# Embedding of a two-layer kernel: image halves first, small loads on ACT's queue, text norm and projection between the first products

## The chip, the cores and the metric
One core of a Trainium2 chip. The time is the device time of one execution in microseconds, lower is better. The kernel before took 1149.47 us in the median of three runs.

## The reference, cut to what matters
The input are four images x (4, 64, 64, 64: image, channel, height, width) and four texts of 32 ids. The model has an embedding, an attention, a mixture of experts, a retention layer and a second mixture of experts. The change touches the embedding alone; all that follows reads its result h.

```python
y = relu(batchnorm(einsum('oc,bchw->bohw', conv1_w, x) + conv1_b))       # 16 channels
wdyn = einsum('ok,bkhw->bohw', conv2_w, y) + conv2_b                      # 9 weights per pixel
patches = unfold(x)                                                      # 9 shifts (i, j) of the padded image
tok = einsum('bckhw,bkhw->bchw', patches, wdyn).reshape(b, h * w, c)
u, a, c = U_w[pos], A_w[ids], C_w[ids]
for _ in range(3):
    p = softmax(einsum('bsd,btd->bst', a, u), axis=-1)
    u = einsum('bst,bsd->btd', p, c) + u
txt = einsum('bse,de->bsd', layernorm(u) * ln_g + ln_b, W) + b
h = concatenate([tok, txt], axis=1)
```

## The kernel before, in words
The kernel is written engine by engine; each engine's instructions run in the order of its block, and semaphores hold the engines together. The embedding has three strands.

**Dynamic weights.** Two images make a pair. SP loads the pair's images as (image, channel) on 128 partitions (xch for pair 0, xch2 for pair 1, L1425). TensorE's conv(pair) (L1549) multiplies both halves of the heights (r = 0, 1) by w1c (L1558), ACT takes the batch norm and ReLU (yact, L1718), TensorE multiplies by w2c (L1568), ACT adds the bias (wdT, L1724) and issues four stores for each half on its own queue (L1728) to DRAM. SP waits for all eight stores of the pair and loads the nine weights of an image back, one row of heights on each partition (wdyn_load, L1431).

**Text.** All 128 tokens stand on 128 partitions. The ids are clipped on VectorE (L1638) and POOL gathers two tables with them (L1765). VectorE waits for eight text loads and the gathers, then makes two copies (L1645, L1646), and three rounds alternate between TensorE (L1594, L1597, L1603), VectorE (L1651 to L1663) and ACT's exponential (L1738). The norm (L1664 to L1669), POOL's power (L1768), the scaling (L1671 to L1673), a transpose (L1606), its copy (L1675), the projection (L1608) and the bias (L1677) end it, all ahead of the first product.

**Products.** rows holds, for an image, three vertical shifts i of the padded image with the heights on the partitions (6 loads of 528 KB, L1421, in the order i = 0, 1, 2). VectorE's taps multiply a shift (i, j) by its weight (L1679), 128 x 2048 elements each. The nine taps of an image make seven terms; two terms are the sum of two taps (tap, tap into pair_b, sum at L1694):

```python
TERMS = (((1, 0),), ((1, 1),), ((1, 2), (2, 0)), ((2, 1),), ((0, 0), (0, 1)), ((0, 2),), ((2, 2),))
```

TensorE's add_terms(b) (L1571) adds each term into PSUM by a product with the identity, four matmuls for a term (L1583), which the trace shows as eight passes. Five buffers (RING) lie between VectorE and TensorE. After an image's seven terms ACT copies the sum into hid (L1732).

The order of the work is written out by hand. TensorE: conv(0), the text transposes and products, add_terms(0), conv(1), add_terms(1 to 3), then the attention. VectorE: batch-norm columns, ids, the whole text, then the taps of images 0 to 3, then the attention's layer norm. ACT: conv(0), the three exponentials, store(0), conv(1), store(1 to 3). SP: four small loads of weights (L1434), ids, image pair 0, the text's eight small loads (L1439 to L1442), the six row loads of image 0, the wait for the stored weights, the weights of images 0 and 1, the rows of image 1, image pair 1, and small loads of the attention. POOL: constants, the batch norm's power (L1762), the two gathers, the text's power.

Of the kernel before, what the change touches and what calls it, by code (L numbers as in the profile page):

```python
# [20 lines left out]
ALU = mybir.AluOpType  # L21
# [3 lines left out]
P = 128  # L25
B, C, HH, WW = 4, 64, 64, 64
D = 64
# [19 lines left out]
NTERM = len(TERMS)  # L47

# [12 lines left out]
def build(nc, a, out, wd_dram, cb_dram):  # L61
    with ExitStack() as ctx:
# [1354 lines left out]
        def _(sp):  # L1417
            def rows_load(b):
                for i in range(3):
                    for c2 in range(2):  # L1420
                        sp.dma_start(rows[64 * c2:64 * c2 + 64, b % 2, i], A["x_rows"][b, c2, i:i + HH]).then_inc(S("rows_in%d" % (b % 2)), 16)  # L1421

            def xch_load(pair):
                for u in range(2):
                    sp.dma_start((xch, xch2)[pair][64 * u:64 * u + 64, :], A["x"][2 * pair + u].rearrange("c h w -> c (h w)")).then_inc(S("xch_in"), 16)  # L1425
# [118 lines left out]
        def _(pe):  # L1544
# [4 lines left out]
            def conv(pair):  # L1549

                pe.wait_ge(S("xch_in"), 32 * (pair + 1))
                for r in range(2):
                    k = 2 * pair + r
                    if pair:
                        pe.wait_ge(S("y_ready"), k - 1)
                    for j in range(4):
                        n = 4 * r + j
                        mm = pe.matmul(ps[32 * j:32 * j + 32, CONV + r, :], w1c[:, :], (xch, xch2)[pair][:, 512 * n:512 * n + 512], start=True, stop=True,  # L1558
                                       skip_group_check=True)
                    mm.then_inc(S("conv_ready"), 1)  # L1560
                for r in range(2):
                    k = 2 * pair + r
                    pe.wait_ge(S("y_ready"), k + 1)
                    if k >= 1:
                        pe.wait_ge(S("wdt_ready"), k)
                    for j in range(4):
                        q = slice(32 * j, 32 * j + 32)
                        mm = pe.matmul(ps[q, WD, :], w2c[q, :], yact[q, r, :], start=True, stop=True, skip_group_check=True)  # L1568
                    mm.then_inc(S("wd_mm"), 1)

            def add_terms(b):  # L1571
# [14 lines left out]
            conv(0)  # L1586


            t = ps[:, TXB, :]
            pe.wait_ge(S("tx_v"), 1)  # L1590
            pe.transpose(t[0:D, 0:P], tx["a"][:, :], ident[:, :]).then_inc(S("tx_pe"), 1)
# [259 lines left out]
```

## Time and profile before

| | us |
|---|---|
| median of 3 runs (lowest, highest) | 1149.47 (1148.27, 1149.66) |
| the profiled execution's own time | 1147.97 |
| its span, first to last instruction | 1146.1 |
| PE, DVE, ACT, POOL busy | 991.8, 742.1, 439.8, 254.3 |
| mean granted TensorE clock | 0.958 of full speed |

The profile is of one execution. PE is TensorE, PEld its weight load, DVE VectorE, ACT ScalarE, POOL GpSimd, SPq and ACTq the DMA queues of SyncE and ScalarE. L1679 is line 1679 of the kernel. An entry such as "[2.51 <-DVE ring L1679]" says how long the engine had been idle before the instruction and what released it. The timeline merges neighbouring instructions of one line, so that "6.68 DVE ... x3" are three taps from the start named. Times in all views are from the start of the span. The embedding takes the first 152 us of it.

### The profile page before, as it was taken

To read this page: it belongs to the slowest core of one execution; us is meant where nothing else is said; L and a number is where in the kernel's file an instruction comes from. 1 tells how busy PE (TensorE), PEld (TensorE's weight loads), DVE (VectorE), ACT (ScalarE), POOL (GpSimd) and SP (SyncE) were. 2 spreads that over 40 slices of the span, in tenths; PEclk is the share of its full clock that TensorE was granted. 3 is DMA by queue.
4 is the path that set the end of the run, shared out by engine and by line. 5 is a ranking of instruction groups with operands and counts; after the bars stand their busy time and mean duration, and the time that the engine had idled before them with its cause. 6 is when DMAs were issued, how large, how long until landed. Compare 5 with 4: busy or idle time off the path is not lost. (4 is left out here: it accounts for less than half of the span.)

```text
span 1146.1 us, 18059 instructions
## 1 busy us (share of the span) xinstructions
PE 991.8 (87%) x7193; PEld 591.2 (52%) x7193; DVE 742.1 (65%) x1368; ACT 439.8 (38%) x640; POOL 254.3 (22%) x174
## 2 busy tenths in 40 slices
PE   2689967599999988999998799999659999999996
PEld 0234445377777754545453477777524444444443
DVE  1799869644444557676767488887546666676652
ACT  1010035323333344454544232322126665565653
POOL 1000024134444351000001144443402212221100
PEclk9799989899999999999999899999769999999998
DMA  8876030000000000000000000010045555585554
GB/s 186 196 160 132 0 87 1 0 4 1 1 1 1 1 28 1 1 1 1 1 1 1 14 29 15 29 29 15 1 112 114 119 129 128 126 183 125 127 122 105
DMA packets 42180, 66.70 MB, mean 58 GB/s; under 512 B 30801, under 2 KB 32817, under 8 KB 40305
## 3 DMA queue, kind: packets, MB, share of 16 engines
q1 hardware_dynamic: 41600, 64.89, 25.3%
q8 instruction: 58, 0.95, 0.4%
q10 hardware_dynamic: 432, 0.59, 0.2%
q14 instruction: 26, 0.21, 0.1%
q0 software_dynamic: 64, 0.07, 0.0%
HBM read 60.14 MB, written 5.36 MB: 57 GB/s over the span
## 5 line engine op out<-in xcount | busy, mean ns | idle before, releaser
L417 POOL TENSOR_TENSOR ln_rs<-ln_ve,nhalf 128x12 f32<-128x12 f32 x44 | 101.4, 2304 | 326.3 <-DVE ln_ve L374 227.8
L1308 ACT ACTIVATE hc<-ps 128x768 f32<-128x768 f32 x176 | 133.0, 807 | 80.5 <-PE ps L611 80.3
L611 PE MATMUL ps<-zc,gw1x 64*64 64x384 f32 x1408 | 133.0, 493 | 9.5 <-DVE zc L1044 9.5
L1044 DVE SCALAR_TENSOR_TENSOR zc<-ztm,cS 128x768 f32<-128x768 f32 x88 | 99.3, 1143 | 47.8 <-DMA cS<-router_weights 45.1
L622 PE MATMUL ps<-hc,gw 64*64 64x384 f32 x1408 | 129.2, 482 | 0.0
L993 DVE TENSOR_TENSOR hc<-hact,ps 128x768 f32<-128x768 f32 x88 | 83.8, 952 | 55.3 <-PE ps L547 34.2
L1583 PE MATMUL ps<-ring,ident 128*128 128x512 f32 x224 | 99.1, 603 | 5.5 <-DVE ring L1679 2.5
L848 DVE TENSOR_TENSOR zs<-sig,ps 128x768 f32<-128x768 f32 x44 | 42.0, 954 | 93.8 <-PE ps L315 90.2
L1274 ACT ACTIVATE hact<-ps,fb 128x768 f32<-128x768 f32 x88 | 74.4, 897 | 53.5 <-PE ps L537 53.5
L622 PEld LDWEIGHTS ps<-hc,gw 64*64 64x64 f32 x1408 | 53.7, 133 | 59.8 <-issue 55.7
L611 PEld LDWEIGHTS ps<-zc,gw1x 64*64 64x64 f32 x1408 | 50.1, 134 | 61.5 <-issue 59.6
L442 POOL TENSOR_TENSOR lnbuf<-hid,ln_mean 128x768 f32<-128x768 f32 x22 | 33.0, 1502 | 209.4 <-DVE ln_mean L430 209.4
L1583 PEld LDWEIGHTS ps<-ring,ident 128*128 128x128 f32 x224 | 43.0, 194 | 61.0 <-issue 52.6
L1395 POOL TENSOR_TENSOR rot<-rA,rB 128x512 f32<-128x512 f32 x33 | 47.8, 1449 | 104.0 <-DVE rB L1102 104.0
L315 PE MATMUL ps<-ztH,wmH 128*128 128x384 f32 x176 | 64.8, 368 | 4.9 <-DVE wmL L840 4.9
L556 PE MATMUL ps<-hc,fw 128*64 128x384 f32 x352 | 67.6, 505 | 0.3 <-DVE hc L993 0.3
L537 PE MATMUL ps<-ztm,fw 64*128 64x384 f32 x352 | 64.0, 483 | 0.7 <-DVEq L878 0.7
L1193 ACT ACTIVATE sig<-ps,bgc 128x768 f32<-128x768 f32 x44 | 39.7, 902 | 63.1 <-PE ps L301 60.9
L1679 DVE TENSOR_TENSOR ring<-rows,wdyn 128x2048 f32<-128x2048 f32 x28 | 62.6, 2284 | 1.2 <-PE ps L1583 1.1
L315 PE MATMUL ps<-ztL,wmH 128*128 128x384 f32 x176 | 60.0, 341 | 0.0
L315 PE MATMUL ps<-ztH,wmL 128*128 128x384 f32 x176 | 59.5, 338 | 0.0
L413 ACT ACTIVATE lnbuf<-lnbuf 128x768 f32<-128x768 f32 x44 | 37.0, 840 | 43.6 <-DVE lnbuf L367 27.1
(227 smaller groups left out, 1717.8 us busy)
## 6 DMA issues: line engine op xcount, KB each, us to landing
cS<-router_weights SPq DMA_DIRECT2D x88, 384.0 KB, 8.9
rows<-in_x_rows_dram SPq DMA_DIRECT2D x24, 528.0 KB, 11.7
tabc<-in_tables_dram SPq DMA_DIRECT2D x11, 384.0 KB, 3.1
out_dram<-hid SPq DMA_DIRECT2D x8, 384.0 KB, 10.8
xch<-in_x_dram SPq DMA_DIRECT2D x2, 1024.0 KB, 10.4
lnbuf<-in_x_dram SPq DMA_DIRECT2D x2, 1024.0 KB, 21.9
wdyn<-dynamic_weights SPq DMA_DIRECT2D x8, 144.0 KB, 3.2
out_dram<-hid SPq DMA_DIRECT2D x4, 256.0 KB, 3.7
```

Source lines behind the costliest of these rows:

```text
L315: mm = pe.matmul(ps[:, 2 + 2 * (k % 2) + h, 0:TW], w[:, 2 * i + h, pair, P * mc:P * mc + P], z[:, g, pair, :], start=(n == 0), stop=(n == 5))
L417: p.tensor_tensor(ln_rs[:, par], ln_ve[:, par], nhalf[:, :], ALU.pow).then_inc(S(ph + "rs_ready"), 1)
L537: mm = pe.matmul(ps[:, 2 * (u % 2) + h, 0:TW], fw1[half[h], P * e:P * e + P], ztm[half[h], par, c, :], start=True, stop=True)
L556: mm = pe.matmul(ps[half[h], 6, 0:TW], fw2[:, e, :], hc[:, u % 4, h, :], start=False, stop=(e == 3), skip_group_check=True)
L611: mm = pe.matmul(ps[half[f], 2 * (u % 2) + h, 0:TW], gw1x[half[h], P * e + 64 * f:P * e + 64 * f + 64], zc[half[h], k, :], start=True, sto ...
L622: mm = pe.matmul(ps[half[h], ZX + r, 0:TW], gw2[half[r], e, :], hc[half[r], u % 4, h, :], start=(e == 0), stop=(e == 7), skip_group_check= ...
L993: v.tensor_tensor(hc[:, u % 4], hact[:, u % 4], ps[:, 4:6, 0:TW], ALU.mult).then_inc(S("mhc_ready"), 1)
L1044: v.scalar_tensor_tensor(zc[:, k:k + 2, :], ztm[:, par, q // 4, :].unsqueeze(1).to_broadcast([P, 2, TW]), 1.0, cS[:, q // 4, e:e + 2, :], ...
L1274: s.activation(hact[:, u % 4], ps[:, b:b + 2, 0:TW], ACT.Gelu, bias=fb1[:, e:e + 1]).then_inc(S("mh_act"), 1)
L1308: s.activation(hc[:, u % 4], ps[:, b:b + 2, 0:TW], ACT.Relu).then_inc(S("xh_act"), 1)
L1583: mm = pe.matmul(ps[:, base + q, :], ident[:, :], ring[:, k % RING, 8 * q:8 * q + 8, :], start=(n == 0), stop=(n == NTERM - 1))
L1679: return v.tensor_tensor(buf, rows[:, u, i, :, j:j + WW], wdyn[:, u, 3 * i + j, :].unsqueeze(1).to_broadcast([P, CP, WW]), ALU.mult)
```

## The change
SP keeps w1c, loads pair 0 in two halves of the heights (xch_half), each with a semaphore of its own, and then image 0's rows in the order i = 1, 2, 0. ids, the batch-norm columns, w2c, w2b and the eight text loads go to ACT's queue, at the head of ACT's block. Of the eight stores of pair 0, SP issues the last two, after a wait for wdT. The convolution is cut into conv_first and conv_second for each half; TensorE does the half 0, the first text round, the half 1, the other two text rounds. VectorE clips the ids before the batch-norm columns and POOL gathers before the batch norm's power. VectorE waits for each shift i of the rows by itself. The text's norm is placed after image 0's term 0, its scaling after term 1, the copy of the turned text (text_turn) between term 2's two taps and the bias (text_bias) ahead of term 2's sum; TensorE's transpose and projection (text_out) stand ahead of its products of term 2. ACT runs one exponential of 128x1 at its start, before its wait for the batch norm. The body of conv, here conv_first and conv_second, is unchanged but for the waits; so is that of text_norm, which holds L1664 to L1669.

```diff
 TERMS = (((1, 0),), ((1, 1),), ((1, 2), (2, 0)), ((2, 1),), ((0, 0), (0, 1)), ((0, 2),), ((2, 2),))
 NTERM = len(TERMS)
+ROWS = (1, 2, 0)
...
             def rows_load(b):
-                for i in range(3):
+                for i in ROWS:
...
+                        sp.dma_start(rows[64 * c2:64 * c2 + 64, b % 2, i], A["x_rows"][b, c2, i:i + HH]).then_inc(S("rows_in%d%d" % (b % 2, i)), 16)
+            def xch_half(r):
+                for u in range(2):
+                    n = slice(2048 * r, 2048 * r + 2048)
+                    sp.dma_start(xch[64 * u:64 * u + 64, n], A["x"][u].rearrange("c h w -> c (h w)")[:, n]).then_inc(S("xch_half%d" % r), 16)
...
-            for dst, src in ((w1c, "conv1_blocks"), (w2c, "conv2_blocks"), (bnv[:, 0:5], "bn_columns"), (w2b, "conv2_column")):
-                sp.dma_start(dst[:, :], A[src]).then_inc(S("embw_in"), 16)
-            sp.dma_start(ids[:, :], A["x_txt"].rearrange("b (s o) -> (b s) o", o=1)).then_inc(S("ids_in"), 16)
-            xch_load(0)
-            for b in range(B):
-                sp.dma_start(tx["u"][TXT * b:TXT * b + TXT, :], A["L0_txt_U_w"][0:TXT, :]).then_inc(S("txt_in"), 16)
-            for dst, src in (("g", "L0_txt_ln_g"), ("b", "L0_txt_ln_b"), ("ob", "L0_txt_b")):
-                sp.dma_start(tx[dst][:, :], A[src].partition_broadcast(P)).then_inc(S("txt_in"), 16)
-            sp.dma_start(tx["wT"][:, :], A["txt_WT"]).then_inc(S("txt_in"), 16)
+            sp.dma_start(w1c[:, :], A["conv1_blocks"]).then_inc(S("embw_in"), 16)
+            xch_half(0)
+            xch_half(1)
             rows_load(0)
+            sp.wait_ge(S("wdt_ready"), 2)
+            for j in range(2, 4):
+                h0 = 8 * (4 + j)
+                sp.dma_start(wd_dram[0, :, h0:h0 + 8, :].rearrange("k h w -> k (h w)"), wdT[32 * j:32 * j + 2 * KK, 1, :]).then_inc(S("wd_stored"), 16)
             wdyn_load(0)
             wdyn_load(1)
             rows_load(1)
...
+            def conv_first(pair, r):
...
+                if pair:
+                    pe.wait_ge(S("xch_in"), 32)
+                    pe.wait_ge(S("y_ready"), k - 1)
+                else:
+                    pe.wait_ge(S("xch_half%d" % r), 32)
...
+            def conv_second(pair, r):
...
             def add_terms(b):
...
+                    if b == 0 and n == 2:
+                        text_out()
                     pe.wait_ge(S("term_ready"), k + 1)
                     for q in range(4):
...
-            conv(0)
...
+            def text_out():
+                pe.wait_ge(S("tx_v"), 15)
+                pe.transpose(t[0:D, 0:P], tx["z"][:, :], ident[:, :]).then_inc(S("tx_pe"), 1)
+                pe.wait_ge(S("tx_v"), 16)
+                pe.matmul(t[:, 128:192], tx["zT"][:, :], tx["wT"][:, :], start=True, stop=True).then_inc(S("tx_pe"), 1)
+            conv_first(0, 0)
+            conv_second(0, 0)
+            pe.wait_ge(S("tx_v"), 1)
+            pe.transpose(t[0:D, 0:P], tx["a"][:, :], ident[:, :]).then_inc(S("tx_pe"), 1)
+            text_round(0)
+            conv_first(0, 1)
+            conv_second(0, 1)
+            text_round(1)
+            text_round(2)
             add_terms(0)
-            conv(1)
+            conv_first(1, 0)
+            conv_first(1, 1)
+            conv_second(1, 0)
+            conv_second(1, 1)
             for b in range(1, B):
                 add_terms(b)
...
             link(v.memset(hid[:, :, NT - 1, :], 0.0))
+            v.wait_ge(S("ids_in"), 16)
+            v.tensor_scalar(idc[:, 0:1], ids[:, :], 0, A["L0_txt_A_w"].shape[0] - 1, ALU.max, ALU.min).then_inc(S("small_ready"), 1)
...
-            v.wait_ge(S("ids_in"), 16)
-            v.tensor_scalar(idc[:, 0:1], ids[:, :], 0, A["L0_txt_A_w"].shape[0] - 1, ALU.max, ALU.min).then_inc(S("small_ready"), 1)
...
-            v.wait_ge(S("root_ready"), 2)
-            link(v.tensor_scalar(tx["z"][:, :], tx["u"][:, :], tx["m"][:, 5:6], None, ALU.mult))
-            link(v.tensor_tensor(tx["z"][:, :], tx["z"][:, :], tx["g"][:, :], ALU.mult))
-            v.tensor_tensor(tx["z"][:, :], tx["z"][:, :], tx["b"][:, :], ALU.add).then_inc(S("tx_v"), 1)
-            v.wait_ge(S("tx_pe"), 11)
-            v.tensor_copy(tx["zT"][:, :], T[0:D, 0:P]).then_inc(S("tx_v"), 1)
-            v.wait_ge(S("tx_pe"), 12)
-            v.tensor_tensor(tx["o"][:, :], T[:, 128:192], tx["ob"][:, :], ALU.add).then_inc(S("txt_done"), 1)
...
+            def text_norm():
...
+            def text_scale():
+                v.wait_ge(S("root_ready"), 2)
+                link(v.tensor_scalar(tx["z"][:, :], tx["u"][:, :], tx["m"][:, 5:6], None, ALU.mult))
+                link(v.tensor_tensor(tx["z"][:, :], tx["z"][:, :], tx["g"][:, :], ALU.mult))
+                v.tensor_tensor(tx["z"][:, :], tx["z"][:, :], tx["b"][:, :], ALU.add).then_inc(S("tx_v"), 1)
+            def text_turn():
+                v.wait_ge(S("tx_pe"), 11)
+                v.tensor_copy(tx["zT"][:, :], T[0:D, 0:P]).then_inc(S("tx_v"), 1)
+            def text_bias():
+                v.wait_ge(S("tx_pe"), 12)
+                v.tensor_tensor(tx["o"][:, :], T[:, 128:192], tx["ob"][:, :], ALU.add).then_inc(S("txt_done"), 1)
+            def tap(b, buf, i, j):
+                if (i, j) in ((1, 0), (2, 0), (0, 0)):
+                    v.wait_ge(S("rows_in%d%d" % (b % 2, i)), 32 * (b // 2 + 1))
+                return v.tensor_tensor(buf, rows[:, b % 2, i, :, j:j + WW], wdyn[:, b % 2, 3 * i + j, :].unsqueeze(1).to_broadcast([P, CP, WW]), ALU.mult)
...
             for b in range(B):
-                u = b % 2
-                v.wait_ge(S("rows_in%d" % u), 16 * 6 * (b // 2 + 1))
-                v.wait_ge(S("wd_in%d" % u), 32 * (b // 2 + 1))
+                v.wait_ge(S("wd_in%d" % (b % 2)), 32 * (b // 2 + 1))
...
-                    term = tap(ring[:, k % RING], u, *taps[0])
+                    term = tap(b, ring[:, k % RING], *taps[0])
                     if len(taps) == 2:
                         link(term)
-                        link(tap(pair_b[:, :, :], u, *taps[1]))
+                        if k == 2:
+                            text_turn()
+                        link(tap(b, pair_b[:, :, :], *taps[1]))
+                        if k == 2:
+                            text_bias()
                         term = v.tensor_tensor(ring[:, k % RING], ring[:, k % RING], pair_b[:, :, :], ALU.add)
                     term.then_inc(S("term_ready"), 1)
+                    if k == 0:
+                        text_norm()
+                    if k == 1:
+                        text_scale()
...
+            s.dma_start(ids[:, :], A["x_txt"].rearrange("b (s o) -> (b s) o", o=1)).then_inc(S("ids_in"), 16)
+            for dst, src in ((bnv[:, 0:5], "bn_columns"), (w2c, "conv2_blocks"), (w2b, "conv2_column")):
+                s.dma_start(dst[:, :], A[src]).then_inc(S("embw_in"), 16)
+            for b in range(B):
+                s.dma_start(tx["u"][TXT * b:TXT * b + TXT, :], A["L0_txt_U_w"][0:TXT, :]).then_inc(S("txt_in"), 16)
+            for dst, src in (("g", "L0_txt_ln_g"), ("b", "L0_txt_ln_b"), ("ob", "L0_txt_b")):
+                s.dma_start(tx[dst][:, :], A[src].partition_broadcast(P)).then_inc(S("txt_in"), 16)
+            s.dma_start(tx["wT"][:, :], A["txt_WT"]).then_inc(S("txt_in"), 16)
             s.wait_ge(S("v_set"), 2)
+            s.activation(tx["m"][:, 6:7], nhalf[:, 0:1], ACT.Exp)
             s.wait_ge(S("bn_ready"), 1)
...
+            def conv_w(pair, r):
...
+                s.activation(wdT[:, r, :], ps[:, 6, :], ACT.Identity, bias=w2b[:, 0:1]).then_inc(S("wdt_ready"), 1)
+                s.wait_ge(S("wdt_ready"), k + 1)
+                for j in range(2 if k == 1 else 4):
+                    h0 = 8 * (4 * r + j)
+                    s.dma_start(wd_dram[pair, :, h0:h0 + 8, :].rearrange("k h w -> k (h w)"), wdT[32 * j:32 * j + 2 * KK, r, :]).then_inc(S("wd_stored"), 16)
...
-            conv(0)
-            for r in range(3):
+            def text_exp(r):
                 s.wait_ge(S("tx_v"), 4 + 4 * r)
                 s.activation(tx["s"][:, :], tx["s"][:, :], ACT.Exp, accum_out=tx["m"][:, 1:2]).then_inc(S("tx_e"), 1)
+            conv_y(0, 0)
+            conv_w(0, 0)
+            text_exp(0)
+            conv_y(0, 1)
+            conv_w(0, 1)
+            text_exp(1)
+            text_exp(2)
             store(0)
-            conv(1)
+            conv_y(1, 0)
+            conv_y(1, 1)
+            conv_w(1, 0)
+            conv_w(1, 1)
             for b in range(1, B):
                 store(b)
...
             p.wait_ge(S("small_ready"), 1)
-            p.tensor_tensor(bnv[:, 6:7], bnv[:, 5:6], bnv[:, 9:10], ALU.pow).then_inc(S("root_ready"), 1)
-            p.wait_ge(S("small_ready"), 2)
             for n, k in (("a", "A"), ("c", "C")):
                 p.indirect_dma_start(out=tx[n][:, :], out_offset=None, in_=A["L0_txt_%s_w" % k],
                                      in_offset=bass.IndirectOffsetOnAxis(ap=idc[:, 0:1], axis=0)).then_inc(S("gath_in"), 16)
+            p.wait_ge(S("small_ready"), 2)
+            p.tensor_tensor(bnv[:, 6:7], bnv[:, 5:6], bnv[:, 9:10], ALU.pow).then_inc(S("root_ready"), 1)
             p.wait_ge(S("tx_v"), 14)
             p.tensor_tensor(tx["m"][:, 5:6], tx["m"][:, 4:5], nhalf[:, 0:1], ALU.pow).then_inc(S("root_ready"), 1)
             once = link = chain(p, "pool_step")
```

## Rows read from the trace of the kernel before

**Rows 1.** Groups by line, 0 to 170 us: count, busy us, mean ns, idle before.
```profile
L1583 PE MATMUL ps<-ring,ident 128*128 128x512 f32 x224 | 99.1, 603 | 5.5 <-DVE ring L1679 2.5 <-DVE ring L1694 1.9 <-ACT wdT L1724 1.1
```

**Rows 2.** Busy times by stretch: length, PE, PEld, DVE, ACT, POOL; clock, DMA share, GB/s.
```profile
78.00:150.00 72.00, 72.00 (x168) 31.58 (x167) 60.79 (x28) 3.76 (x2) 0.00 (x0) 1.00 0.31 66
```

**Rows 3.** Timeline, the products: start us, us, engine, line, what, idle before.
```profile
40.02 6.68 DVE L1679 TENSOR_TENSOR ring<-rows,wdyn 128x2048 f32<-128x2048 f32 x3
...
42.35 16.19 PE L1583 MATMUL ps<-ring,ident 128*128 128x512 f32 x32 [2.51 <-DVE ring L1679]
...
60.47 1.98 PE L1583 MATMUL ps<-ring,ident 128*128 128x512 f32 x4 [1.92 <-DVE ring L1694]
...
152.20 0.95 DVE L364 TENSOR_REDUCE ln_sum<-hid 128x12 f32<-128x768 f32 x1 [11.87 <-ACT hid L1732]
```

**Rows 4.** Timeline, the text on VectorE and TensorE.
```profile
19.15 0.20 DVE L1645 COPY tx_o<-tx_u 128x64 f32<-128x64 f32 x1 [12.99 <-DMA tx_wT<-in_txt_WT_dram]
...
24.70 0.30 PE L1591 MATMUL ps<-ident,tx_a 128*64 128x128 f32 x1
...
25.38 0.30 PE L1594 MATMUL ps<-ident,tx_u 128*64 128x128 f32 x1 [0.38 <-DVE tx_aT L1648]
...
28.90 0.30 PE L1594 MATMUL ps<-ident,tx_u 128*64 128x128 f32 x1 [0.35 <-DVE tx_u L1661]
...
31.33 0.44 PE L1603 MATMUL ps<-tx_c,tx_p 32*32 32x64 f32 x8 [1.43 <-DVE tx_p L1658]
...
32.12 0.42 PE L1594 MATMUL ps<-ident,tx_u 128*64 128x128 f32 x1 [0.34 <-DVE tx_u L1661]
...
35.43 0.22 DVE L1664 TENSOR_REDUCE tx_m<-tx_u 128x1 f32<-128x64 f32 x1
...
37.53 0.25 DVE L1671 TENSOR_SCALAR tx_z<-tx_u,tx_m 128x64 f32<-128x64 f32 x1 [0.70 <-POOL tx_m L1768]
...
38.81 0.28 DVE L1675 COPY tx_zT<-ps 64x128 f32<-64x128 f32 x1 [0.51 <-PE ps L1606]
...
39.88 0.22 DVE L1677 TENSOR_TENSOR tx_o<-ps,tx_ob 128x64 f32<-128x64 f32 x1 [0.78 <-PE ps L1608]
```

**Rows 5.** Timeline, the dynamic weights of pair 0.
```profile
16.98 3.64 PE L1558 MATMUL ps<-xch,w1c 128*32 128x512 f32 x16 [16.98 <-DMA xch<-in_x_dram]
...
19.05 1.28 ACT L1718 ACT_TABLE_LOAD   x1 [19.05 <-PE ps L1558]
...
23.60 1.60 ACTq L1728 DMA_DIRECT2D dynamic_weights<-wdT  x4
...
33.10 2.69 SPq L1431 DMA_DIRECT2D wdyn<-dynamic_weights  x4
```

**Rows 6.** DMA issues at 0.8, 9.8, 10.4, 11.7, 34.0 us; last column us to landing.
```profile
w1c<-in_conv_blocks_dram SPq DMA_DIRECT2D x1, 16.0 KB, 1.8
...
rows<-in_x_rows_dram SPq DMA_DIRECT2D x1, 528.0 KB, 14.8
...
rows<-in_x_rows_dram SPq DMA_DIRECT2D x1, 528.0 KB, 16.6
...
rows<-in_x_rows_dram SPq DMA_DIRECT2D x1, 528.0 KB, 20.1
...
wdyn<-dynamic_weights SPq DMA_DIRECT2D x1, 144.0 KB, 3.1
```

**Rows 7.** DMA queues, 23.6 to 29, then 29 to 32: packets, MB, share (q1 SP, q10 ACT).
```profile
q1 hardware_dynamic: 177, 1.22, 103.1%
...
q10 hardware_dynamic: 214, 0.29, 29.9%
```

**Rows 8.** Timeline, SP's issues of the images and of image 0's rows.
```profile
3.13 1.19 SPq L1425 DMA_DIRECT2D xch<-in_x_dram  x2
...
8.50 3.79 SPq L1421 DMA_DIRECT2D rows<-in_x_rows_dram  x6
```

**Rows 9.** Busy times by stretch, 46 to 47 us; columns as in rows 2.
```profile
46.00:47.00 1.00, 1.00 (x4) 0.49 (x3) 0.97 (x2) 0.00 (x0) 0.00 (x0) 0.86 0.97 194
```

More of the change, by code:

```diff
@@ L1547, in _ @@
             pe.wait_ge(const_ready, 1)
[L1549 to L1569, printed above, removed]
+            def conv_first(pair, r):
+                k = 2 * pair + r
+                if pair:
[3 more added lines that the diff above has]
+                    pe.wait_ge(S("xch_half%d" % r), 32)
+                for j in range(4):
+                    n = 4 * r + j
+                    mm = pe.matmul(ps[32 * j:32 * j + 32, CONV + r, :], w1c[:, :], (xch, xch2)[pair][:, 512 * n:512 * n + 512], start=True, stop=True,
+                                   skip_group_check=True)
+                mm.then_inc(S("conv_ready"), 1)
+            def conv_second(pair, r):
+                k = 2 * pair + r
+                pe.wait_ge(S("y_ready"), k + 1)
+                if k >= 1:
+                    pe.wait_ge(S("wdt_ready"), k)
+                for j in range(4):
+                    q = slice(32 * j, 32 * j + 32)
+                    mm = pe.matmul(ps[q, WD, :], w2c[q, :], yact[q, r, :], start=True, stop=True, skip_group_check=True)
+                mm.then_inc(S("wd_mm"), 1)
             def add_terms(b):
@@ L1584, in add_terms, with text_round @@
                     mm.then_inc(S("term_used"), 1)
[L1586 removed]
             t = ps[:, TXB, :]
[L1590 to L1592 removed]
+            def text_round(r):
                 pe.wait_ge(S("tx_v"), 2 + 4 * r)
@@ L1708, in _ @@
+            s.dma_start(tx["wT"][:, :], A["txt_WT"]).then_inc(S("txt_in"), 16)
             s.wait_ge(S("v_set"), 2)
+            s.activation(tx["m"][:, 6:7], nhalf[:, 0:1], ACT.Exp)
             s.wait_ge(S("bn_ready"), 1)
-            def conv(pair):
-                for r in range(2):
-                    k = 2 * pair + r
-                    s.wait_ge(S("conv_ready"), k + 1)
-                    if pair:
-                        s.wait_ge(S("wd_mm"), k - 1)
-                    s.activation(yact[:, r, :], ps[:, 4 + r, :], ACT.Relu, bias=bnv[:, 8:9], scale=bnv[:, 7:8]).then_inc(S("y_ready"), 1)
-                for r in range(2):
-                    k = 2 * pair + r
-                    s.wait_ge(S("wd_mm"), k + 1)
-                    if pair:
-                        s.wait_ge(S("wd_stored"), 16 * 8)
-                    s.activation(wdT[:, r, :], ps[:, 6, :], ACT.Identity, bias=w2b[:, 0:1]).then_inc(S("wdt_ready"), 1)
-                    s.wait_ge(S("wdt_ready"), k + 1)
-                    for j in range(4):
-                        h0 = 8 * (4 * r + j)
-                        s.dma_start(wd_dram[pair, :, h0:h0 + 8, :].rearrange("k h w -> k (h w)"), wdT[32 * j:32 * j + 2 * KK, r, :]).then_inc(S("wd_stored"), 16)
@@ new lines, in conv_y @@
+            def conv_y(pair, r):
+                k = 2 * pair + r
+                s.wait_ge(S("conv_ready"), k + 1)
+                if pair:
+                    s.wait_ge(S("wd_mm"), k - 1)
+                s.activation(yact[:, r, :], ps[:, 4 + r, :], ACT.Relu, bias=bnv[:, 8:9], scale=bnv[:, 7:8]).then_inc(S("y_ready"), 1)
+            def conv_w(pair, r):
+                k = 2 * pair + r
+                s.wait_ge(S("wd_mm"), k + 1)
+                if pair:
+                    s.wait_ge(S("wd_stored"), 16 * 8)
+                s.activation(wdT[:, r, :], ps[:, 6, :], ACT.Identity, bias=w2b[:, 0:1]).then_inc(S("wdt_ready"), 1)
[3 more added lines that the diff above has]
+                    s.dma_start(wd_dram[pair, :, h0:h0 + 8, :].rearrange("k h w -> k (h w)"), wdT[32 * j:32 * j + 2 * KK, r, :]).then_inc(S("wd_stored"), 16)
```

22 lines of the change are left out of this document (7 added, 15 removed).

## The prediction, made before the change was built
> **What bounds the kernel now.** I began with the groups by line of the first 170 us, because the change touches the embedding alone and what follows waits for its end. The largest group there is TensorE's 224 identity products of line 1583, 99.1 us [rows 1]. The busy times by stretch then show TensorE without a pause from 78 to 150 us while VectorE has 60.8 of the 72 us [rows 2]: the last part of the embedding is TensorE's, not VectorE's. The timeline says where that begins. VectorE starts the first product at 40.02; TensorE gets term 0 at 42.35; the last time that it waits for a term is at 60.47, for image 0's term 4 (counted from 0), the second that is a sum of two products (line 1694) [rows 3]. From there each term takes 8 passes of 0.43 us (99.1 us hold some slower ones), 3.4 us, while VectorE's single terms take 2.3. So what counts is when term 4 of image 0 is ready; a later term 4 moves the end of the embedding (VectorE's layer norm starts at 152.20) by as much.
>
> Before 40.02 there are three chains. The text chain: VectorE waits for the last text load until 19.15; the first transpose is behind both halves of the convolution on TensorE, at 24.70; the three rounds are over at 35.43, norm and projection at 40.02 [rows 4]. The dynamic weights: the image is there at 16.98, ACT issues the stores from 23.60, and SP can load them back only at 33.10 [rows 5]. The second of image 0's two loads starts 0.65 later and lands in 3.1 us [rows 6], so they are there at 36.85. Third, the rows of image 0 land up to 31.8 (issued at 11.7, 20.1 to landing [rows 6]). So the text holds the start up by 3.2 us, and no more; that is what moving it can give at most if nothing else moves.
>
> **The queues.** Between 23.6 and 29 us eight stores are being issued on ACT's queue, and in that stretch not one of its packets moves: all 177 are SP's. ACT's come between 29 and 32, when SP's rows end [rows 7]. I read this as one line in order of issue, whichever engine issues. By the Trainium skill, page "DMA: Bandwidth & Descriptors", section "Queues, rings and completion order", each DMA engine takes turns between its queues packet by packet; by that rule these stores would have moved at once. The row goes the other way. I keep the rule as a rival below.
>
> **The change, part by part.**
> - Image halves first. The image's first issue moves from 3.13 [rows 8] to behind one small load on SP, 1.25 (one place of 0.47 after 0.78): the whole stream of 5.3 MB is 1.9 us earlier. The rows' last load then lands at 31.8 - 1.9 = 29.9.
> - Small loads on ACT. This is the dear part. Before, all text loads were issued ahead of the rows. Now SP issues w1c, four half images of 0.6 us and from 3.65 on a row load each 0.63 us [rows 8], while ACT issues twelve loads, the text's weights last. ACT's stores took 0.40 each with the gap [rows 5], SP's larger loads 0.63. I take 0.45, nearer to ACT's own; the last starts at 0.8 + 11 x 0.45 = 5.8. The fourth row load starts at 5.55. So four row loads, 2.2 MB, are ahead of it. The fourth was issued at 10.4 and took 16.6 [rows 6, 8]: 27.0, less 1.9 gives 25.1, and I take 25.3 for the text. At 0.40 three are ahead: 9.8 + 14.8 - 1.9 = 22.7. At 0.63, or if the issues have to wait for room, all six: 30.1. The ids land at about 2.6 (a small load: 1.8 [rows 6]), so the two gathers are issued at about 3.5 and 5 and are no later than the text.
> - Convolution by halves. With T for the text's landing: the first round's transposes start at T + 1.2 (24.70 less the two copies' 0.5 stands for T, the next transpose follows 0.7 later by the same operations), and a round takes 28.90 to 32.12, 3.2; its last product ends 2.9 after its start [rows 4]. So TensorE turns to the second half at T + 4.1. The first half of the convolution took from 16.98 to its stores' issue at 23.60; without ACT's 1.28 for the table load that is 5.3 [rows 5]: its stores can be issued at T + 9.4. Stores on two queues, two issues each: 0.6 to the second, 1.8 to land as the small load of w1c did [rows 6]: T + 11.9 (below it, nothing; above it 3.1, the landing of a load of 144 KB). Two loads back, 0.65 + 3.1 and the waits: **first product at T + 15.8**. The text's rounds 2 and 3 start at T + 8.7 and end at T + 15.1, so they are hidden by 0.7. With T = 25.3: 41.1, against 40.02.
> - Early table load. It was 1.28 us on the weights' way, which ended at a store that waited for the rows. Now it is ahead of the first half, which lands at about 9; hidden, 0. Without cover it would be 1.3.
> - Batch-norm columns behind the ids. Their five short operations and POOL's power are hidden by the image's landing, 0. If w2b lands with the image, up to 2.
> - Rows in the order of use, a wait each. The third pair is needed last, but all six are there before T + 15.8: 0.
> - Norm and projection between the products. From 35.43 to 40.02 is 4.6, less VectorE's waits of 0.70, 0.51 and 0.78 [rows 4]: 2.6, and four joints of 0.06: 2.9 us more on VectorE before term 4. And a new wait: text_turn stands between term 2's two taps and waits for a transpose that stands on TensorE behind the passes of terms 0 and 1. VectorE is there 9.2 after its first tap (three taps of 2.3, norm 1.45, scale 0.8). TensorE starts 2.33 after it [rows 3]. At 46.1 its granted clock went from 0.5 to 1 (0.86 in the mean of 46 to 47) [rows 9], 3.8 after the first pass; by then 4.5 passes of 0.85, the other 11.5 at 0.43, then 0.4 for the transpose: 2.3 + 3.8 + 4.9 + 0.4 = 11.4. VectorE stands for 2.2, with all queued behind: the pair's tap, the sum, terms 3 and 4. At full clock throughout it would be 0.7; at half throughout 7. I take 2.2, since before the products TensorE has the same short text products as in the rows. Sum: 2.9 + 2.2 = **5.1**.
> - SP issues the last two stores, and its loads for images 1 to 3 move with the first product. Image 1's last row load is issued 6 after the first load of the weights (six issues of 0.63 behind 2.69 [rows 5, 8]), so 2.2 after the first product; with the longest landing, 20.1, that is 22.3, and it is needed 30.3 after it: 0.
>
> **Sum.** Start 41.1 - 40.0 = +1.1, between the products +5.1: +6.2. The profiled execution took 1147.97 around its span of 1146.1 and would take 1154.2; it was 1.5 under the median of the runs, 1149.47, so I name 1155.7. A measurement of this kernel can tell about 0.2%, 2.3 us.
>
> **The rivals.**
> 1. Text behind all six row loads (T = 30.1, first product 45.9): +5.9 + 5.1 = +11.0, 1160.5. For it: twelve issues more compete with SP's. Against: the pace of ACT's stores.
> 2. ACT's loads take turns with SP's packet by packet, so the text lands before 18.3 (above it, T + 15.8 would be the later). Then only SP's own two stores hold up, behind the rows in SP's queue: landed at 29.9 + 0.3, two loads and the waits 3.9: first product at 34.1, -5.9 + 5.1 = -0.8, 1148.7: no change. Against: [rows 7]. This is what the rule of the Trainium skill named above would do here.
> 3. Faster: the same turns, and TensorE comes to text_turn's transpose ahead of VectorE (the products find it at full clock), so that the place between the products costs its operations alone: -5.9 + 2.9 = -3.0, 1146.5. It decides from a first product under 34.8. Against: TensorE has nothing to do in the 4 us before it.
> 4. ACT issues quickly or takes turns with SP in its favour, two row loads ahead: row loads land 2.4 apart, so T = 22.7 - 2.4 = 20.3, first product 36.1, -3.9 + 5.1 = +1.2, 1150.7. If the change does not do what it says (small loads do not go ahead of anything), that is my forecast.
>
> **How the numbers follow.** Forecast 0.50 (three to five row loads ahead, +3.6 to +8.4); rival 1 0.12; rival 2 0.16; rival 3 0.11; rival 4 0.11. The range reaches from rival 2's 1148.7, a little rounded down, to rival 1's 1160.5 and leaves out rival 3. Slower: forecast and rival 1 and a little of 4, 0.65; same: rival 2 and most of 4, 0.23; faster 0.12.
>
> **What would show it.** VectorE's first text copy near 25 and not before 19; ACT's queue with few packets before the rows' third pair; first tap near 41; a wait of VectorE for TensorE of some 2 us ahead of the copy tx_zT; term 4 some 25.5 after the first tap instead of 20.4. It is wrong if the text loads land before 19, or if TensorE still waits for terms after image 0's term 4, for then the end would not follow it one for one.

## The result, and the profile after

The changed kernel took 1161.87 us in the median of 4 runs (1161.78 to 1162.15), the kernel before 1149.57 in 4 runs beside them (1148.27 to 1150.56): ratio 1.0108, interval 1.0091 to 1.0126, 12.3 us slower. I had named 1155.7 with a range up to 1160.5, so the result lies outside. The profiled execution took 1162.15 around a span of 1160.3.

The timeline of the changed kernel, in the columns of [rows 3] to [rows 5]:

```profile
7.71 1.28 ACT L1757 ACT_TABLE_LOAD   x1 [7.71 <-issue]
...
9.42 1.93 PE L1562 MATMUL ps<-xch,w1c 128*32 128x512 f32 x8 [9.42 <-DMA w2b<-in_conv_column_dram]
...
29.98 0.20 DVE L1663 COPY tx_o<-tx_u 128x64 f32<-128x64 f32 x1 [18.80 <-DMA tx_wT<-in_txt_WT_dram]
...
39.73 0.67 SPq L1446 DMA_DIRECT2D dynamic_weights<-wdT  x2
...
41.95 2.69 SPq L1437 DMA_DIRECT2D wdyn<-dynamic_weights  x4
...
45.88 2.29 DVE L1713 TENSOR_TENSOR ring<-rows,wdyn 128x2048 f32<-128x2048 f32 x1 [0.38 <-DMA wdyn<-dynamic_weights]
...
48.23 9.83 PE L1591 MATMUL ps<-ring,ident 128*128 128x512 f32 x16 [3.01 <-DVE ring L1713]
...
49.40 2.28 DVE L1713 TENSOR_TENSOR ring<-rows,wdyn 128x2048 f32<-128x2048 f32 x1
49.56 2.54 POOL L1828 TENSOR_TENSOR tx_m<-tx_m,nhalf 128x1 f32<-128x1 f32 x1 [39.15 <-DVE tx_m L1690]
...
52.14 0.25 DVE L1695 TENSOR_SCALAR tx_z<-tx_u,tx_m 128x64 f32<-128x64 f32 x1 [0.45 <-POOL tx_m L1828]
...
57.89 0.27 PE L1614 MATMUL ps<-ident,tx_z 128*64 128x128 f32 x1
58.27 0.28 DVE L1702 COPY tx_zT<-ps 64x128 f32<-64x128 f32 x1 [3.16 <-PE ps L1614]
...
72.18 4.49 DVE L1713 TENSOR_TENSOR ring<-rows,wdyn 128x2048 f32<-128x2048 f32 x2
...
164.04 0.95 DVE L365 TENSOR_REDUCE ln_sum<-hid 128x12 f32<-128x768 f32 x1 [11.86 <-ACT hid L1782]
```

Four times carry the story. The text lands at 29.98 (before 19.15 [rows 4]; 25.3 predicted). The first product starts at 45.88 (before 40.02 [rows 3]), 15.9 after the text. Term 4 is ready at 72.3, where VectorE goes on to the next taps, 26.4 after the first product; before it was 20.4 after it (TensorE's 60.47 [rows 3] less 0.06). The layer norm starts at 164.04 against 152.20: +11.84, of which 5.86 are the later start and 5.99 lie between the products. The profiled executions differ by 14.2; the 2.3 that the embedding doesn't hold come later. The medians differ by 12.3 only, and I don't explain the rest.

What bounds the embedding held: TensorE from image 0's term 4 on. The group of the identity products and the busy times of the stretch that answers to 78 to 150 us (columns as in [rows 1, 2]):

```profile
L1591 PE MATMUL ps<-ring,ident 128*128 128x512 f32 x224 | 101.8, 617 | 8.3 <-DVE ring L1730 4.2 <-DVE ring L1713 3.0 <-ACT wdT L1774 1.0
```

```profile
48.00:54.00 6.00, 5.77 (x7) 2.47 (x8) 5.30 (x12) 0.00 (x0) 2.54 (x1) 1.00 1.00 214
...
90.00:162.00 72.00, 71.95 (x168) 31.54 (x166) 60.65 (x28) 3.77 (x3) 0.00 (x0) 1.00 0.31 66
```

From 90 to 162 us it is the same picture as [rows 2]: TensorE full, 168 passes in 72 us, VectorE with time to spare. The idle time before the identity products grew from 5.5 [rows 1] to 8.3.

Where the text's 30 us come from is in the view of the DMA queues. Landings of the changed kernel's loads (issued at 2.21, 2.69 to 4.50, 5.13, 5.76, 6.40, 7.07 and 6.9 us; last column us to landing), then packets by queue from 14 to 16 us (q1 SP, q10 ACT):

```profile
w2b<-in_conv_column_dram ACTq DMA_DIRECT2D x1, 0.5 KB, 7.2
...
tx_u<-in_L_txt_U_w_dram ACTq DMA_DIRECT2D x4, 8.0 KB, 11.2
...
tx_g<-in_L_txt_ln_g_dram ACTq DMA_DIRECT2D x1, 32.0 KB, 16.7
...
tx_b<-in_L_txt_ln_b_dram ACTq DMA_DIRECT2D x1, 32.0 KB, 20.8
...
tx_ob<-in_L_txt_b_dram ACTq DMA_DIRECT2D x1, 32.0 KB, 23.2
tx_wT<-in_txt_WT_dram ACTq DMA_DIRECT2D x1, 16.0 KB, 22.9
...
rows<-in_x_rows_dram SPq DMA_DIRECT2D x1, 528.0 KB, 22.8
...
q1 hardware_dynamic: 66, 0.42, 98.8%
q10 hardware_dynamic: 65, 0.01, 5.7%
```

66 packets of SP's and 65 of ACT's in the same 2 us, but 0.42 MB against 0.01. The queues take turns packet by packet. The same view counts 81 packets under 512 bytes: ACT's 65, and 16 of SP's 66; SP's other 50 hold the 0.42 MB, 8 KB each. A text load of 128 rows is 8 packets of 256 bytes on each of 16 engines, and the view counts one small packet more for each engine and load (a load of 16 rows shows 32 packets, see q_probe3 below). 65 packets in 2 us are 4 on each engine, so nine take some 4.4 us for 32 KB. The landings say the same: tx_g at 21.8, tx_b at 26.6, 4.7 apart. SP's stream isn't slowed by it: its last row load landed at 6.9 + 22.8 = 29.7, where the prediction had 29.9. This is the turn-taking that the Trainium skill gives (page "DMA: Bandwidth & Descriptors", section "Queues, rings and completion order"), and here the trace agrees with it. My rival 2 had drawn the wrong time from that rule: it let a small load go through at once, where it is as slow as its count of packets.

### The profile page after: what moved, and what is told of

Read it like the earlier page. It is cut to its first block and busy times, and to the rows that moved or that the text cites. A ratio compares the mean times of both kernels' runs of the same rounds, so it can differ in the third digit from the quotient of the medians.

```text
span 1160.3 us, 18071 instructions
## 1 busy us (share of the span) xinstructions
PE 996.9 (86%) x7193; PEld 592.6 (51%) x7193; DVE 741.1 (64%) x1368; ACT 440.2 (38%) x641; POOL 256.2 (22%) x174
## 5 line engine op out<-in xcount | busy, mean ns | idle before, releaser
L1591 PE MATMUL ps<-ring,ident 128*128 128x512 f32 x224 | 101.8, 617 | 8.3 <-DVE ring L1730 4.2
```

What stands on the lines that cost most here:

```text
L1591: mm = pe.matmul(ps[:, base + q, :], ident[:, :], ring[:, k % RING, 8 * q:8 * q + 8, :], start=(n == 0), stop=(n == NTERM - 1))
```

## The experiments

Theory A, the prediction's: packets move in the order of issue, so what counts is how many row loads are ahead. Theory B: turns, packet by packet. The table gives, from each kernel's trace, the text's landing (VectorE's first copy), the first product, and the layer norm's start, then the median and the ratio to the kernel before on the same chip.

| kernel | text | first product | layer norm | median | ratio (interval) |
|---|---|---|---|---|---|
| before | 19.15 | 40.02 | 152.20 | 1148.7 to 1149.7 | |
| after | 29.98 | 45.88 | 164.04 | 1161.87 | 1.0108 (1.0091, 1.0126) |
| e_split_wait | 19.05 | 35.04 | 152.85 | 1151.67 | 1.0017 (1.0007, 1.0027) |
| e_text_on_sp | 16.99 | 34.40 | 152.56 | 1151.03 | 1.0008 (0.9997, 1.0020) |
| e_norm_before | 29.18 | 49.29 | 161.46 | 1159.59 | 1.0098 (1.0076, 1.0121) |
| e_text_sp_norm | 16.98 | 37.10 | 149.27 | 1146.94 | 0.9980 (0.9967, 0.9993) |
| e_turn_late | 16.62 | 34.54 | 149.36 | 1147.36 | 0.9985 (0.9972, 0.9999) |
| e_late_issue | 27.49 | 43.49 | 162.24 | 1161.05, one run | |
| v_slack | 16.98 | 34.69 | 147.05 | 1145.39 | 0.9969 (0.9957, 0.9982) |
| v_weights_first | 16.74 | 30.21 | 145.06 | 1140.60 | 0.9929 (0.9906, 0.9952) |
| v_weights_first_5 | 16.84 | 29.65 | 143.11 | 1141.61 | 0.9929 (0.9913, 0.9945) |
| v_weights_first_b | 16.54 | 29.67 | 143.73 | 1141.40 | 0.9921 (0.9903, 0.9939) |

**A probe in the kernel before** (q_probe): two unused loads on ACT's queue after the first half of the convolution.

```diff
+ if k == 0:
+     s.dma_start(probe[0:16, 0, :], A["L0_txt_U_w"][0:16, :]).then_inc(S("probe_in"), 16)
+     s.dma_start(probe[:, 1, :], A["L0_txt_U_w"][0:P, :]).then_inc(S("probe_in"), 16)
```

> The kernel before with two extra small loads from DRAM into a buffer of their own, issued on ACT's queue at about 19 us, while SP's row loads (all issued by 12.3) are still moving until about 31: one of 16 rows of 256 B, one of 128 rows. Theory of one line in order of issue: neither moves before the rows are through, both land at 31 or later, with the stores. Theory of turns, one packet of ACT's queue for one of SP's: the first lands near 21.5, the second (8 packets on each engine, a turn of about 0.6 us each) near 25. If they land early and the stores of the same queue still wait until 29, the stores' wait has a reason of its own.

Issued at 19.56 and 19.99. Their landings, then the packets of 26 to 27 us:

```profile
probe<-in_L_txt_U_w_dram ACTq DMA_DIRECT2D x1, 32.0 KB, 12.0
probe<-in_L_txt_U_w_dram ACTq DMA_DIRECT2D x1, 4.0 KB, 8.4
...
q1 hardware_dynamic: 32, 0.23, 98.4%
q10 hardware_dynamic: 32, 0.00, 4.9%
```

32 to 32: turns, beside rows still under way. But the load of 16 rows, one for each engine, took 8.4, and ACT's first packets came only some 6 us after the issue. One run took 1151.92; its first product came at 42.65, 2.6 later than before, with ACT's two issues ahead of its batch norm.

**Three small loads** (q_probe3): loads of 16 rows at three times.

```diff
+ s.dma_start(probe[0:16, 0, :], A["L0_txt_U_w"][0:16, :]).then_inc(S("probe_in"), 16)
+ s.wait_ge(S("xch_in"), 32)
+ s.dma_start(probe[0:16, 1, :], A["L0_txt_U_w"][0:16, :]).then_inc(S("probe_in"), 16)
...
+ if k == 1:
+     s.dma_start(probe[0:16, 2, :], A["L0_txt_U_w"][0:16, :]).then_inc(S("probe_in"), 16)
```

> The kernel before with three extra loads of 16 rows of 256 B (one packet on each engine) into a buffer of their own on ACT's queue: at about 6, 17 and 21 us, all while SP has more queued than has moved. In the first probe the loads of 19.6 and 20.0 moved from 26 on, packet by packet in turn with SP's. Theory of a line of some 6 to 7 us that every packet goes through, which the queues fill in turns: each of the three lands 7 to 9 us after its issue (14, 25, 29). One line in order of issue for everything: the second and third land only with the end of the rows, 31 or later. Turns without a line: each lands within 3 us.

Issued at 6.20, 16.47 and 20.28; then the packets of 22 to 24 and of 26 to 28 us:

```profile
probe<-in_L_txt_U_w_dram ACTq DMA_DIRECT2D x1, 4.0 KB, 9.8
...
probe<-in_L_txt_U_w_dram ACTq DMA_DIRECT2D x1, 4.0 KB, 8.0
...
probe<-in_L_txt_U_w_dram ACTq DMA_DIRECT2D x1, 4.0 KB, 8.1
...
q1 hardware_dynamic: 67, 0.43, 98.5%
q10 hardware_dynamic: 32, 0.00, 2.8%
...
q1 hardware_dynamic: 62, 0.45, 104.4%
q10 hardware_dynamic: 32, 0.00, 2.6%
```

All row loads had been issued by 12.3, and the last landed after 31. The second and third probe were issued after them and landed at 24.5 and 28.4, ahead of them. That refutes A. Turns alone don't explain 8 us for so few packets, though: with much queued on SP, the first packets on ACT's idle queue moved some 6 us after the issue in all four probes. The mechanism of this delay stays open. It gives [rows 7] a second reading, which I hold for the right one: stores issued from 23.60 that move only from 29 were in this delay, not behind the rows. One run took 1148.60, no slower than the kernel before.

**Text split in two waits** (e_split_wait): the projection's weights ahead of the norm's three loads, which are waited for only at the scaling.

```diff
- v.wait_ge(S("txt_in"), 16 * 8)
+ v.wait_ge(S("txt_in"), 16 * 5)
...
  v.wait_ge(S("root_ready"), 2)
+ v.wait_ge(S("txt_late"), 48)
...
+ s.dma_start(tx["wT"][:, :], A["txt_WT"]).then_inc(S("txt_in"), 16)
  for dst, src in (("g", "L0_txt_ln_g"), ("b", "L0_txt_ln_b"), ("ob", "L0_txt_b")):
-     s.dma_start(tx[dst][:, :], A[src].partition_broadcast(P)).then_inc(S("txt_in"), 16)
+     s.dma_start(tx[dst][:, :], A[src].partition_broadcast(P)).then_inc(S("txt_late"), 16)
- s.dma_start(tx["wT"][:, :], A["txt_WT"]).then_inc(S("txt_in"), 16)
```

> The changed kernel with the text weights wT issued on ACT's queue right behind the four loads of u, and the three broadcast loads (g, b, ob) last, waited for only at text_scale. Line in order of issue: wT, issued at 5.1, is behind three row loads and lands near 22, as tx_g did in the changed kernel; the first product is at 22 + 15.9 = 38. Turns: wT has 4 packets on each engine behind u's last (14 us), lands near 17; the first product is held by SP's two stores behind the rows and comes at 34. Either way the end follows the first product one for one: about 8 us (line) or 12 us (turns) under the changed kernel's 1161.9.

The weights, issued at 5.12, landed at 19.0, between the 17 said for turns and the 22 said for the line; by the number alone this run doesn't decide. They are 10.9 earlier than in the changed kernel, with the issue 1.95 earlier: the three broadcast loads, whose packets filled the time from 17 (the last of tx_u) to 29.6 (tx_ob) there, are no longer ahead of them. The first product came 15.99 after it, as T + 15.8 says. The kernel stays 2 us above the one before, though its first product is 5 earlier: that is the price of the norm between the products, below. All loads are still on ACT's queue here, so most of the loss is got back by the order on that queue and a wait for the five loads that the rounds need.

**Text on SP's queue** (e_text_on_sp): the eight loads between the image halves and the rows.

```diff
  xch_half(1)
+ for b in range(B):
+     sp.dma_start(tx["u"][TXT * b:TXT * b + TXT, :], A["L0_txt_U_w"][0:TXT, :]).then_inc(S("txt_in"), 16)
+ for dst, src in (("g", "L0_txt_ln_g"), ("b", "L0_txt_ln_b"), ("ob", "L0_txt_b")):
+     sp.dma_start(tx[dst][:, :], A[src].partition_broadcast(P)).then_inc(S("txt_in"), 16)
+ sp.dma_start(tx["wT"][:, :], A["txt_WT"]).then_inc(S("txt_in"), 16)
  rows_load(0)
```

> The changed kernel with the eight text loads back on SP, between the second image half and the rows. Both theories: text at 19.1 - 1.9 = 17.2, first product no longer at T + 15.9 = 33.1 but held by SP's two stores behind the rows, near 34; the place between the products costs its 6.0 as in the changed kernel. About 1150, no change against the kernel before. If the early issue of the other small loads on ACT's queue costs too, text lands later than 17.2.

```profile
34.40 2.29 DVE L1718 TENSOR_TENSOR ring<-rows,wdyn 128x2048 f32<-128x2048 f32 x1 [1.90 <-DMA wdyn<-dynamic_weights]
```

The first product now waits 1.90 for the weights, as rival 2 had it, and no longer for the text's rounds. The text lands 13.0 earlier and the embedding ends 11.5 earlier (152.56 against 164.04); the medians above the kernel before are 1.35 and 12.3. So the place of eight loads of 144 KB in all, on ACT's queue beside the rows instead of ahead of them on SP's, costs 11 us under one wait for all eight, nine tenths of the loss. The same page of the Trainium skill says, in its section "Rules for kernel authors", that spreading DMAs over the issuing engines doesn't help the bandwidth and only saves issue time. The rate bears the first half out (0.43 MB in 2 us with both queues, 0.46 MB with SP's alone in the kernel before, 20 to 22 us). The issue time wasn't all that changed here: by this run the spread cost 11 us of waiting, and the measurement decides.

**Norm ahead of the products** (e_norm_before), loads as changed; the calls between the taps go.

```diff
+ text_out()
  add_terms(0)
...
+ text_norm()
+ text_scale()
+ text_turn()
+ text_bias()
  for b in range(B):
```

> The changed kernel with norm, scaling, turn and bias put back ahead of the first product, all else as changed. Text still at 30.0. My theory (term 4 of image 0 sets the end): rounds end at 45.5, the norm and projection take 4.6, so the first product is at 50.1 instead of 45.9 (+4.2), and term 4 comes 20.4 instead of 26.4 after it (-6.0): the end is 1.8 us earlier, 1160. The rival, that the norm between the products is hidden as the change means it: the end is 4 us later, 1166.

The first product comes 20.1 after the text instead of 15.9, term 4 then 20.39 after it instead of 26.4: 6.0 saved for 4.2. The embedding ends 2.6 earlier, of which 0.8 are the text's earlier landing. The time can't tell this: the intervals of 1.0098 and 1.0108 overlap.

**Both** (e_text_sp_norm): the edits of the last two together, which leaves the halves, the earlier rows, the early table load, four small loads on ACT's queue and the last two stores on SP's.

> The changed kernel with both dear parts taken back: text loads on SP ahead of the rows, norm and projection ahead of the first product. What is left is the image in halves, the stream 1.9 us earlier, the early table load, rows in the order of use. Text at 17.0, rounds over at 32.5 as in the run with text on SP, norm and projection 4.6: first product at 37.1 against 40.0 before, and term 4 follows 20.4 later: 2.9 us under the kernel before, 1146.8. The rival, that the halves as such cost: no better than before.

2.9 earlier in the trace than the kernel before, 2.3 in the median. This is the part of the change that pays; which of its edits does it wasn't run apart. Against e_text_on_sp the embedding ends 3.3 earlier and the ratio is 0.0028 lower, 3.2 us: the norm's place between the products costs that much.

**The turn late** (e_turn_late): on e_text_on_sp, norm and scaling still after terms 0 and 1, but text_turn after term 6 and text_bias after image 1's term 1; TensorE's transpose ahead of its products of term 6, its projection ahead of the second convolution.

> The run with the text on SP, with norm and scaling where the change has them (after terms 0 and 1) and only the turned copy and the bias moved out (behind image 0's term 6 and image 1's second term, TensorE's part ahead of term 6 and of the second convolution). The wait of 3.2 for TensorE and the two short operations go, norm, scaling and the wait for POOL's power stay: term 4 ready 20.4 + 2.7 = 23.1 after the first tap instead of 26.4, TensorE's transpose and projection add 0.8 later: 2.5 under the run with text on SP, 1148.5. If the wait for TensorE is only a sign of slack that comes back elsewhere: 1151.

```profile
64.80 0.28 DVE L1711 COPY tx_zT<-ps 64x128 f32<-64x128 f32 x1 [2.93 <-PE ps L1619]
```

Term 4 is ready 22.9 after the first product. So the wait for TensorE between term 2's taps and the two short operations that went with it are worth 3.2 (149.36 against 152.56), and what is left there, with the wait for POOL, 2.5. At its new place VectorE waits 2.93 for the transpose, after term 4, and the end doesn't see it.

**All of it after term 4** (v_slack): on e_text_on_sp, text_norm after term 4, text_scale after 5, text_turn after 6.

```diff
- if k == 0:
+ if k == 4:
      text_norm()
- if k == 1:
+ if k == 5:
      text_scale()
+ if k == 6:
+     text_turn()
+ if k == 8:
+     text_bias()
```

> The changed kernel with the text loads on SP, and the norm after term 4 of image 0, the scaling after term 5, the turned copy after term 6, the bias after image 1's second term; TensorE's transpose ahead of term 6 and its projection ahead of the second pair's convolution. If only what is ahead of term 4 sets the end, the 6.0 us between the products shrink to TensorE's own transpose and projection, about 1: first product 34.4 as in the run with text on SP, end 34.4 - 40.0 + 1 = 4.6 under the kernel before, 1145. If VectorE has no slack there either: as the run with text on SP, 1151.

The same operations beside the same taps:

```profile
56.48 2.54 POOL L1832 TENSOR_TENSOR tx_m<-tx_m,nhalf 128x1 f32<-128x1 f32 x1 [46.01 <-DVE tx_m L1699]
...
62.50 0.28 DVE L1711 COPY tx_zT<-ps 64x128 f32<-64x128 f32 x1 [0.47 <-PE ps L1619]
```

POOL is as slow as in the changed kernel and the end doesn't see it: the first product is 0.3 later than in e_text_on_sp, term 4 comes 20.4 after it, and 3.8 us are gained on the kernel before.

**Text issued late** (e_late_issue): e_split_wait with the text loads behind ACT's wait for the batch norm, issued from 11.85 to 15.8, when all six row loads had been issued.

> The run with the split wait, and ACT issues the eight text loads only after its wait for the batch norm, at 11 to 16 us, when all of SP's row loads (3.8 to 7.6) have been issued. One line in order of issue: u and wT are behind all six row loads and land at 30.5 or later, first product 46.5. Turns: they enter the line from 11.3 on, 12 packets on each engine at a turn of 0.6 us, and come out 6.5 later: wT lands near 25.5, first product 41.5.

The packets of 24 to 26 us, and the weights' landing:

```profile
q1 hardware_dynamic: 66, 0.42, 95.7%
q10 hardware_dynamic: 67, 0.02, 6.5%
...
tx_wT<-in_txt_WT_dram ACTq DMA_DIRECT2D x1, 16.0 KB, 13.8
```

With all six row loads ahead, A puts the text behind the rows. The weights, issued at 13.65, landed at 27.45, ahead of the last row load (about 28.9), of A's 30.5 of the changed kernel's 29.98, where they had been issued at 7.07. The 25.5 said for turns was 2 short: it counted 12 packets on each engine, and with the small one of each load they are 17. The layer norm started 1.8 earlier than in the changed kernel, yet the one run took 1161.05, so its time shows nothing either way.

**Weights ahead of the last rows** (v_weights_first, timed again as v_weights_first_5): on v_slack, the shift i = 0, needed last, is issued behind the stores' and the first weights' turn, and half 1 of the convolution starts before the text's first round, on ACT too.

```diff
- rows_load(0)
+ rows_load(0, ROWS[:2])
  sp.wait_ge(S("wdt_ready"), 2)
...
  wdyn_load(0)
+ rows_load(0, ROWS[2:])
  wdyn_load(1)
...
+ conv_first(0, 1)
  pe.wait_ge(S("tx_v"), 1)
...
- text_round(0)
- conv_first(0, 1)
- conv_second(0, 1)
+ text_round(0, lambda: conv_second(0, 1))
```

> As the run before, and the row loads of shift 0, needed last, issued behind the stores and the first image's weights; TensorE does both halves' first product as the image lands and the second half's second product in the gap of text round 0. Stores issued near 21.6, rows of shifts 1 and 2 through at 23, stores landed at 24.6, weights at 28.4, text rounds over at 28.5: first product near 28.7, 11.3 earlier than before, less 1 for the projection: about 1139.5. If then the later rows and image pair 1 come late (they need 7 MB, till 60 us, and the second convolution starts at 59.5), 2 to 3 us of it are lost: 1142.

> The fastest version once more, for a firmer ratio: 1140 to 1141, ratio near 0.993.

```profile
16.60 1.58 ACTq L1784 DMA_DIRECT2D dynamic_weights<-wdT  x4
...
21.06 0.68 SPq L1451 DMA_DIRECT2D dynamic_weights<-wdT  x2
...
26.40 1.33 SPq L1437 DMA_DIRECT2D wdyn<-dynamic_weights  x2
27.77 1.28 SPq L1422 DMA_DIRECT2D rows<-in_x_rows_dram  x2
...
30.21 6.70 DVE L1724 TENSOR_TENSOR ring<-rows,wdyn 128x2048 f32<-128x2048 f32 x3 [2.22 <-DMA wdyn<-dynamic_weights]
```

The first product is 4.5 earlier than in v_slack, 1.5 later than said. The second measurement (v_weights_first_5) confirms the ratio: 7 to 9 us under the kernel before and some 20 under the changed one. The two edits weren't run apart. New in the trace: the convolution of images 2 and 3 waits 1.11 for its image (1.41 in the second profile). In the first profile the granted clock was 0.50 from 70 to 72 us, at the start of image 1's products, and the last 168 passes took 1.7 longer than in the second, where it was 1.00; so the layer norm started at 145.06 in the one and at 143.11 in the other.

**Image pair 1 earlier** (v_weights_first_b): one shift of image 1's rows ahead of the pair, two behind it.

```diff
- rows_load(1)
+ rows_load(1, ROWS[:1])
  xch_load(1)
+ rows_load(1, ROWS[1:])
```

> The fastest version with image pair 1 issued behind the first of image 1's three shifts, since the second convolution waited 1.1 us for it. If that wait was lost time: 1 us less, and VectorE's later wait for image 2's weights shrinks too; near 1139.5. If the later shifts of image 1 now come late for VectorE: as before or slower.

That wait is gone, image 1's products start at 67.58 instead of 68.66, but TensorE's first passes there take 0.85 instead of 0.43, at a granted clock of 0.50 from 69 to 71 us, and the time is the same, 1141.40. The first profile of v_weights_first has such slow passes too, so they aren't this edit's doing alone. The end no longer follows the front alone here.

## Why the prediction was wrong

- **What bounds the embedding:** right. Term 4 later by 11.85, the layer norm by 11.84. Other runs depart from it, because TensorE's passes took longer for the same work: e_split_wait (term 4 earlier by 0.2 than in the kernel before, the norm later by 0.65; the 40 passes from term 2 on took 20.51 instead of 19.62 and never waited for term 4), e_late_issue (8.4 and 10.0; the last 168 took 74.06 instead of 72.37), and v_weights_first (term 4 earlier by 9.8, the norm by 7.1 and, in the second profile, by 10.3 and 9.1), with its wait for the images besides. So a later term 4 moves the end by as much only where TensorE's passes keep their pace and nothing else holds them.
- **T = 25.3, by "one line in order of issue" with four row loads ahead:** the step that failed, by 4.7 of the 5.6 that the embedding missed (29.98 against 25.3). The order of issue doesn't decide (q_probe3, e_late_issue); the count of packets on ACT's queue does, one turn each, behind a delay of some 6 us. I had taken one row of packets, [rows 7], as proof against the turns, and it had two readings. The issue pace of 0.45 was also short: 0.45 for the first four of ACT's loads, 0.60 to 0.63 for the later ones, which alone would have given six row loads ahead. Rival 1's T of 30.1 and first product of 45.9 met the measured ones by another mechanism, which is luck; q_probe3 and e_late_issue tell them apart.
- **Rival 2 and 3** had the right mechanism and the wrong T, "before 18.3": no term for the packets of twelve loads. e_text_on_sp has the T that they wanted (16.99), and there the first product came at 34.40 (34.1 said) and the time at +1.35 (-0.8 said).
- **First product at T + 15.8:** 15.9, 16.0 in the two runs where the text is last. Stores on two queues and the convolution by halves were sized well.
- **Between the products +5.1:** 5.99. The operations' 2.9 hold 2.4, POOL's wait 0.45; the wait for TensorE was 3.16 instead of 2.2. TensorE took 9.83 for the two terms where I had reckoned 3.8 + 4.9: the slow passes lasted to 54.0, 5.8 us instead of 3.8. (The 0.7 at full clock comes to 0.4 by the same terms.)
- **Edits costed at nothing:** the table load was hidden (7.71 to 9.0, ahead of the 9.42 of the convolution). w2b, "up to 2", landed at 9.4, some 0.3 after the first half of the image (issued at 1.25 and 1.87, 5.2 and 7.2 to landing), and held TensorE that long; in front of a text at 30 it cost nothing. The rows were never waited for.
- **By parts**, from the runs: text loads on ACT +11, norm between the products +3.2 to +3.3, the halves, the earlier rows and what else is left -2.3 to -2.9. They are the steps of one chain of runs (after, e_text_on_sp, e_text_sp_norm, before), so that they add up proves nothing of itself.

## What to carry to other kernels

Don't put loads of many short rows on a second queue beside a stream of large packets when something waits for them: on this kernel each short packet there waited for a large one's turn, half a microsecond a packet and engine, behind a delay of some 6 us. Put them ahead of the stream on its own queue, or issue first what is waited for first and wait for that alone. Fewer and larger packets should help by the same count; no run here tried it. Small work that must share an engine with the critical chain belongs after the point from which another engine sets the end, not before it: after term 4 it cost 0.2 us in v_slack's trace (term 4 earlier by 5.3, the layer norm by 5.15). And where one row seems to refute a rule, look for a second cause for that row before building on it.

## What was not expected of the hardware

- A load of 16 rows on ACT's queue landed 8.0 to 9.8 us after its issue while SP had much queued. On the same queue the ids and the batch-norm columns, issued at 0.79 and 1.24 in the changed kernel, took 2.2 and 1.9. POOL's two gathers there, issued at 3.56 and 5.07, landed after 9.4 and 9.5, and none of their packets moved before 10 us: a third queue with the same kind of delay.
- POOL's power on 128x1 took 2.54 beside VectorE's tap, which reads two 128x2048 operands, and ended 0.4 after the tap; alone, in the kernel before, it took 0.58, and the wait for it was 0.70 in all [rows 4]. The Trainium skill says (page "GPSIMD Engine Reference", section "1. Specifications") that the two engines contend for their way to SBUF when VectorE has two inputs there; the trace agrees.
- The granted clock read 1.00 from 48 to 54 us while 7 passes took 5.77 us, 0.82 each; at the same 1.00 from 90 to 162 us a pass took 0.43. Ahead of the seven TensorE had only short products of the text and the convolution, with gaps. In the kernel before, passes of that duration stand at a recorded 0.50 (2 in each us from 43 to 45), the lower level. So I take the duration of a pass for the better sign of its level here; that the record was wrong from 48 to 54 us is my reading, and no run tests it.
